# Splitting the state stage's products in three, moving delta and the gates' copies, and reordering the opening of a fused transformer kernel

## The edit

The opening's step `abs` is taken apart into `abs` (absolute values and their sum, ScalarE), `sum` (over the partitions, TensorE), `cut` (threshold and first comparison, VectorE) and `quant` (second comparison, VectorE), and these are put between the steps of the first norm. In the state stage the groups of `xdt`, `xbc` and `mo` are issued as three parts of four matmuls in three units that follow one another, with what empties the bank in the fourth unit; a side item of three parts starts only in the second unit of a round (u = 1). The four `du` (delta and delta times x) join the step of the logarithms (`dtl`). ScalarE's copy of a gated block becomes a step of its own, `ghi`, one unit behind `gate`, and `glo` comes one unit later than it did.

```diff
-def use(step, out):
-    return [step], [out]
+def use(step, out, parts=1):
+    return [[step + ((v,) if parts > 1 else ())] for v in range(parts)] + [[out]]
 
 def dt_side(ch):
-    side = [([("xc2", ch, m)], None) for m in range(4)]
-    side += [use(("xdt", ch), ("dts", ch)), use(("xbc", ch), ("bct", ch)), use(("trb", ch), ("btx", ch))]
+    side = [[[("xc2", ch, m)]] for m in range(4)]
+    side += [use(("xdt", ch), ("dts", ch), 3), use(("xbc", ch), ("bct", ch), 3), use(("trb", ch), ("btx", ch))]
     for m in range(4):
-        side += [use(("dt", ch, m), ("dta", ch, m)), ([("dte", ch, m)], None)]
-    side += [([("dtl", ch)], None)] + [([("du", ch, m)], None) for m in range(4)]
+        side += [use(("dt", ch, m), ("dta", ch, m)), [[("dte", ch, m)]]]
+    side += [[[("dtl", ch)] + [("du", ch, m) for m in range(4)]]]
 
 def leave_side():
-    side = [use(("mo", 0, i), ("mox", 0, i)) for i in range(TC)]
+    side = [use(("mo", 0, i), ("mox", 0, i), 3) for i in range(TC)]
...
-        for late, x in ((SUM + 1, "gate"), (SUM + 2, "glo")):
+        for late, x in ((SUM + 1, "gate"), (SUM + 2, "ghi"), (SUM + 3, "glo")):
...
         if held:
-            out += held
-            held = None
-        if side and (side[0][1] is None or u in (1, 2, 3, 6)):
-            now, held = side.pop(0)
-            out += now
+            out += held.pop(0)
+        elif side and (len(side[0]) == 1 or u == 1 or (len(side[0]) == 2 and u in (2, 3, 6))):
+            held = list(side.pop(0))
+            out += held.pop(0)
...
 def steps():
-    out = [("load",), ("abs", 0)]
-    out += [x for seg in norm_steps(0, 0) for x in seg]
-    out += [("abs", 1), ("const",)]
+    stat0, stat1, rstd, nrm0, nrm1, tr, xn0, xn1 = (seg[0] for seg in norm_steps(0, 0))
+    out = [("load",), ("abs", 0), stat0, stat1, ("sum", 0), rstd, ("cut", 0), ("abs", 1), nrm0, nrm1, tr, ("quant", 0), xn0, xn1,
+           ("sum", 1), ("cut", 1), ("quant", 1), ("const",)]
...
# TensorE: one part of xdt or xbc (mo likewise, 256 columns wide)
+                    t = group(bank7(x, ch)[0:n, :], [q for k in range(4) for q in three([w[:, k, c0:c0 + n] for w in X3], [w[:, k, :] for w in XC2])][4 * v:4 * v + 4],
+                              start=v == 0, stop=v == 2)
...
# ScalarE
-                elif x == "gate":
+                elif x == "ghi":
```

More of the change, by code:

```diff
@@ L338, in enter_steps @@
     yield [("silu", ch)]
-def use(step, out):
-    return [step], [out]
+def use(step, out, parts=1):
+    return [[step + ((v,) if parts > 1 else ())] for v in range(parts)] + [[out]]
 def dt_side(ch):
-    side = [([("xc2", ch, m)], None) for m in range(4)]
-    side += [use(("xdt", ch), ("dts", ch)), use(("xbc", ch), ("bct", ch)), use(("trb", ch), ("btx", ch))]
+    side = [[[("xc2", ch, m)]] for m in range(4)]
+    side += [use(("xdt", ch), ("dts", ch), 3), use(("xbc", ch), ("bct", ch), 3), use(("trb", ch), ("btx", ch))]
     for m in range(4):
-        side += [use(("dt", ch, m), ("dta", ch, m)), ([("dte", ch, m)], None)]
-    side += [([("dtl", ch)], None)] + [([("du", ch, m)], None) for m in range(4)]
+        side += [use(("dt", ch, m), ("dta", ch, m)), [[("dte", ch, m)]]]
+    side += [[[("dtl", ch)] + [("du", ch, m) for m in range(4)]]]
     return side + [use(("tru", ch, i), ("dut", ch, i)) for i in range(TC)]
 def leave_side():
-    side = [use(("mo", 0, i), ("mox", 0, i)) for i in range(TC)]
+    side = [use(("mo", 0, i), ("mox", 0, i), 3) for i in range(TC)]
     for seg in norm_steps(5, 0):
[L360 to L363, removed]
+        side.append([[x] for x in seg] if seg[0][0] == "tr1" else [seg])
     return side
@@ L371, in dt_alone @@
         yield [("xc2", 0, m)]
-    for x in (("xdt", 0), ("xbc", 0), ("dts", 0), ("bct", 0), ("dt", 0, 0), ("dt", 0, 1), ("dta", 0, 0), ("trb", 0), ("dt", 0, 2), ("dta", 0, 1),
+    for x in (*(("xdt", 0, v) for v in range(3)), *(("xbc", 0, v) for v in range(3)), ("dts", 0), ("bct", 0), ("dt", 0, 0), ("dt", 0, 1), ("dta", 0, 0), ("trb", 0), ("dt", 0, 2), ("dta", 0, 1),
               ("dte", 0, 0), ("btx", 0), ("dt", 0, 3), ("dta", 0, 2), ("dte", 0, 1), ("dta", 0, 3), ("dte", 0, 2), ("dte", 0, 3), ("dtl", 0)):
@@ L390, in state_steps @@
     pairs = [(ch, n) for ch in range(NCH) for n in range(0, DN, 2)]
-    held = None
+    held = []
     out = [("bringC", 0, 1)]
     n_units = len(units)
-    for k in range(n_units + SUM + 3):
+    for k in range(n_units + SUM + 4):
         u = k % 8
@@ L415, in state_steps @@
         if held:
-            out += held
-            held = None
-        if side and (side[0][1] is None or u in (1, 2, 3, 6)):
-            now, held = side.pop(0)
-            out += now
+            out += held.pop(0)
+        elif side and (len(side[0]) == 1 or u == 1 or (len(side[0]) == 2 and u in (2, 3, 6))):
+            held = list(side.pop(0))
+            out += held.pop(0)
         yield out
         out = []
-    yield held or []
+    for last in held:
+        yield last
     assert not any(sides)
@@ L523, in build @@
         asum = sig("s_abs", of("abs"))
-        qsum = sig("s_abs_sum", of("abs"))
-        wq = sig("s_wquant", of("abs"))
+        qsum = sig("s_abs_sum", of("sum"))
+        wq = sig("s_wquant", of("quant"))
         con = sig("s_const", [()])
@@ L615, in build @@
         xcd = sig("s_xc2", of("xc2"))
-        xdd, xbd2 = sig("s_xdt", of("xdt")), sig("s_xbc", of("xbc"))
+        xdd, xbd2 = (sig(n_, [x[1:2] for x in plan if x[0] == w and x[2] == 2]) for n_, w in (("s_xdt", "xdt"), ("s_xbc", "xbc")))
         dth, dtl = sig("s_dt_hi", of("dts")), sig("s_dt_lo", of("dts"))
@@ L636, in cmd @@
             return (cmb_ if n % 2 else cma).at(ch, n, m)
-        gth, gtl = sig("s_gate_hi", of("gate")), sig("s_gate", of("glo"))
+        gth, gtl = sig("s_gate_hi", of("ghi")), sig("s_gate", of("glo"))
         gtu = sig("s_gate_u", of("gate"))
-        mod, mox = sig("s_mo", of("mo")), sig("s_mo_x", of("mox"))
+        mod, mox = sig("s_mo", [x[1:3] for x in plan if x[0] == "mo" and x[3] == 2]), sig("s_mo_x", of("mox"))
         mol, mlx = sig("s_mol", [(i,) for i in range(TC)]), sig("s_mol_x", [(i,) for i in range(TC)])
@@ L923, in tensor_program @@
             for x, *a in plan:
-                if x == "abs":
+                if x == "sum":
                     i, = a
@@ L1203, in tensor_program @@
                     group(bank(k % 4), [q for kk_ in range(2) for q in three([w[:, kk_, m * P:m * P + P] for w in W3], xn(kk_, ch))]).then_inc(*ind.inc(ch, m))
[L1204 to L1215, removed]
+                elif x in ("xdt", "xbc"):
+                    ch, v = a
+                    if v == 0:
+                        if x == "xdt" and ch == 0:
+                            pe.wait_ge(*mws.at(4))
+                            pe.wait_ge(*xno.at(4, 1, 1))
+                        claim7(x, ch)
+                        pe.wait_ge(*xcd.at(ch, 3))
+                    c0, n = (0, P) if x == "xdt" else (P, 64)
+                    t = group(bank7(x, ch)[0:n, :], [q for k in range(4) for q in three([w[:, k, c0:c0 + n] for w in X3], [w[:, k, :] for w in XC2])][4 * v:4 * v + 4],
+                              start=v == 0, stop=v == 2)
+                    if v == 2:
+                        t.then_inc(*(xdd if x == "xdt" else xbd2).inc(ch))
                 elif x == "dt":
@@ L1278, in tensor_program @@
                 elif x == "mo":
[L1279 to L1283, removed]
+                    _, i, v = a
+                    if v == 0:
+                        wait7("mo", 0, i)
+                        if i == 0:
+                            pe.wait_ge(*gtl.at(0, 3))
+                    t = group(bank(7)[:, 0:D], [q for k in range(4) for q in three([y[:, k, i * P:i * P + P] for y in XC2], [w[:, k, :] for w in P3])][4 * v:4 * v + 4],
+                              start=v == 0, stop=v == 2)
+                    if v == 2:
+                        t.then_inc(*mod.inc(0, i))
                 elif x == "mol":
@@ L1297, in build @@
                   "dt": ("dta", dab), "trb": ("btx", btc), "tru": ("dut", dut)}
-        early7 = [x for x in plan if x[0] in after7 and x[1] == 0 and (x[0] in ("xdt", "xbc", "dt", "trb", "tru") or x in (("spB", 0, 1), ("spC", 0, 0)))]
-        ring7 = [x for x in plan if x[0] in after7 and x not in early7 and x[0] not in ("xn",)]
+        fills = [x[:-1] if x[0] in ("xdt", "xbc", "mo") else x for x in plan if x[0] in after7 and (x[0] not in ("xdt", "xbc", "mo") or x[-1] == 0)]
+        early7 = [x for x in fills if x[1] == 0 and (x[0] in ("xdt", "xbc", "dt", "trb", "tru") or x in (("spB", 0, 1), ("spC", 0, 0)))]
+        ring7 = [x for x in fills if x not in early7 and x[0] not in ("xn",)]
         def bank7(*here):
@@ L1306, in emptied @@
             out, done = after7[name]
-            assert plan.index((out, *key)) < plan.index(here)
+            assert plan.index((out, *key)) < plan.index(here if here in plan else here + (0,))
```

(12 more changed lines are left out.)

## What the kernel has to compute

```python
x = x + 0.5 * ffn(layernorm(x))         # weights cut to -1, 0, 1
x = x + attention(layernorm(x))
x = x + 0.5 * ffn(layernorm(x))
x = x + 0.5 * experts(layernorm(x))
x = x + mamba(layernorm(x))
x = x + 0.5 * experts(layernorm(x))

def absmean_quant(w):                   # ffn
    scale = mean(abs(w))
    return sign(w) * (abs(w) >= scale * 0.7)

# mamba: DI = 512 channels, DN = 16 states, DR = 128
x_dbl = x_conv @ x_proj.T               # dt_low (128), Bm (16), Cm (16)
delta = softplus(dt_low @ dt_proj.T + bias)
h[l] = exp(delta * A) * h[l-1] + delta * Bm * x_conv      # for each channel and state
y = sum_n(h * Cm) + x_conv * D
out = (y * silu(z)) @ out_proj.T
```

## Where the time went without the edit

| what | value |
|---|---|
| median of 3 runs | 969.37 us (968.88 to 972.72) |
| the profiled execution | 972.23 us, span 970.6 us |
| granted TensorE clock, mean | 0.848 of full speed |
| TensorE busy | 726.0 us (75%) |
| VectorE busy | 597.2 us (62%) |
| ScalarE busy | 370.5 us (38%) |
| GpSimd busy | 346.0 us (36%) |

### Its profile

One profiled execution on the slowest core, in us unless ns is written; L12 is line 12 of the kernel. 1 busy time (PEld: TensorE's weight loads), 2 busy tenths in 40 slices (PEclk: granted clock), 3 DMA queues, 4 the chain that ended last, 5 costly groups with the idle time before them and its releaser, 6 DMA issues. The chain is left out here.

```text
span 970.6 us, 11119 instructions
## 1 busy us (share of the span) xinstructions
PE 726.0 (75%) x3706; PEld 497.3 (51%) x3706; DVE 597.2 (62%) x1012; ACT 370.5 (38%) x753; POOL 346.0 (36%) x422
## 2 busy tenths in 40 slices
PE   1975688788889597869529478599768888666991
PEld 1764545344432576758427345355435454455880
DVE  4963545656740494734266776698886999763233
ACT  3321034334674232123215645766443555120330
POOL 2122123211111120526610044467654677125362
PEclk9988687679995797879859879899989999867996
DMA  4848124020000551156220000000023000103435
GB/s 166 277 60 116 22 36 67 2 34 2 1 1 1 236 195 34 67 175 183 105 78 0 1 0 1 0 1 1 1 96 164 0 1 1 34 16 117 132 121 173
DMA packets 37640, 65.98 MB, mean 68 GB/s; under 512 B 11618, under 2 KB 27618, under 8 KB 35954
## 3 DMA queue, kind: packets, MB, share of 16 engines
q1 hardware_dynamic: 33074, 52.89, 19.5%
q0 software_dynamic: 4512, 12.39, 3.5%
HBM read 39.65 MB, written 21.69 MB: 63 GB/s over the span
## 5 line engine op out<-in xcount | busy, mean ns | idle before, releaser
L1277 PE MATMUL PS<-FB,C 128*128 128x512 f32 x256 | 136.9, 635 | 5.3 <-DVE FB L1927 4.9
L1372 ACT ACTIVATE FA<-PS 128x512 f32<-128x512 f32 (+3 forms) x192 | 80.3, 497 | 71.5 <-PE PS L1048 70.9
L2053 POOL TENSOR_TENSOR FB<-FB,RBF 128x512 f32<-128x512 f32 x51 | 65.8, 1290 | 86.9 <-DVE FB L1918 86.9
L2004 POOL TENSOR_SCALAR_AFFINE_SELECT FA<-FA 128x128 f32<-128x128 f32 x128 | 36.1, 292 | 133.0 <-ACT FA L1372 131.0
L514 PE MATMUL PS<-C,FB 128*128 128x128 f32 x250 | 44.8, 303 | 50.5 <-DVE FB L1582 30.6
L2034 POOL DMA_INDIRECT GY<-FB x62 | 60.7, 979 | 53.1 <-DVE FB L1814 21.9
L1650 DVE TENSOR_REDUCE FA<-PS 128x2 f32<-128x1024 f32 (+2 forms) x64 | 67.4, 1086 | 12.0 <-PE PS L1027 11.7
L1048 PE MATMUL PS<-RA 64*128 64x512 f32 (+3 forms) x192 | 64.5, 490 | 7.8 <-ACT FA L1372 6.2
L514 PEld LDWEIGHTS PS<-C,FB 128*128 128x128 f32 x250 | 35.5, 157 | 61.7 <-DVE FB L1582 31.7
L1171 PE MATMUL PS<-WE,FB 128*128 x248 | 61.9, 394 | 0.0
L2044 POOL TENSOR_TENSOR FB<-WE,FB 128x512 f32<-128x512 f32 x32 | 43.5, 1359 | 48.3 <-ACT FB L1480 48.3
(11 more groups left out here) (264 smaller groups left out, 1625.7 us busy)
## 6 DMA issues: line engine op xcount, KB each, us to landing
WE<-in_wr SPq DMA_DIRECT2D x8, 1536.0 KB, 11.2
FB<-GX SPq DMA_DIRECT2D x14, 520.0 KB, 3.8
RA<-RA SPq DMA_DIRECT2D x48, 128.0 KB, 4.9
FB<-GY SPq DMA_DIRECT2D x8, 512.0 KB, 5.8
GX<-GX SPq DMA_DIRECT2D x1, 4030.0 KB, 27.5
GX<-FA SPq DMA_DIRECT2D x1, 3968.0 KB, 16.2
FA<-in_w SPq DMA_DIRECT2D x2, 1024.0 KB, 7.1
FA<-in_qkvo SPq DMA_DIRECT2D x1, 1536.0 KB, 20.1
```

The costliest lines, as they stand in the source:

```text
L1277: pe.matmul(bank(m), ident, shc[k % 4], start=n == 0, stop=n == DN - 1).then_inc(*yad.inc(ch, n, m))
L1372: act.activation(PT[n % 12][:, c0:], bank(4 + ring_no[(x, *a)] % 3)[:, c0:], ACT.Exp, scale=0.25).then_inc(*exd.inc(*a))
L2053: pool.tensor_tensor(shc[k % 4], sh[k % 5], Cs[(stc.no[ch, n] - 1) % 2], ALU.mult).then_inc(*cma.inc(ch, n, m))
```

## Forecast, written ahead of the run

The prediction took the three places touched to be bound by waiting rather than full engines, with VectorE setting the state stage's pace. Gains of 5 + 6.5 + 6 + 6 = 23.5 us, less 2, gave 948 us, range 941 to 957.

## On the chip

The kernel now needs 1.5% less time.

The kernel after the change takes 956.95 us (median of 4 runs, 953.59 to 962.06), the kernel before 971.05 us in the same comparison (4 runs, 968.88 to 974.32): ratio 0.9849 with the 95% interval 0.9813 to 0.9884, so 14.1 us less. Its profiled execution took 962.06 us (span 960.5 us), the slowest of its four.

What follows compares the result with a forecast made beforehand.

Steps and rivals of the forecast that it cites:

- collisions: Whole kernel: 2 us taken off the summed gain for new collisions, none of them named.
- the term of 6 us for the products in parts: State stage: three parts hide some work, 1.5 us for each of two projections, 1 us for each of four output products.
- the term for the gates: State stage: later copy removes four VectorE waits of 1.31 us, about 5 us, and 1 more ending the second half.
- the opening: Kernel start: reordered steps bring the first up product from 22.51 to near 17.5 us, everything behind it about 5 us earlier.
- Delta behind the logarithms: State stage, VectorE: logarithms and deltas together take about 6.5 us instead of 13.3, a gain of 6 to 7 us.

## Looking back

### Why the prediction came near and where its sum failed

**The outcome.** The change makes the kernel 14.1 us faster (971.05 to 956.95 us, ratio 0.9849, interval 0.9813 to 0.9884). I had forecast 948 us, 21.4 us below the 969.37 us measured then, from a sum of 23.5 us less 2 for collisions, and a range of 941 to 957 us. The time measured lies at the very edge of that range, and that it lies inside is partly luck: the term of 6 us for the products in parts was not there at all, and the term for the gates came out 3 us larger than I had it.

The main cause is in the state stage, where VectorE sets the pace, and there it is the gates: ScalarE's copy of a gated block, which waited for VectorE's gate, no longer stands ahead of the next exponential. Putting the copy back lengthened the scans concerned by 9.0 us and the kernel by 8.0 us (964.97 us, ratio 0.9927, interval 0.9890 to 0.9963). The whole stretch from the first scan to the last went from 271.0 to 258.1 us: 5.4 us in scans 0 to 60, with the projections and delta, 6.3 us in scans 60 to 72 and 2.7 us behind scan 124, both with gates, and 1.6 us lost in between, with the output products. Another 4.9 us come from the opening, and 3.2 us were lost ahead of the first scan.

**The opening: right in size, one overlap wrong.** I said that VectorE's cutting of the first weights and ScalarE's late absolute values hold back the first up product, that it would start near 17.5 us instead of 22.5, and that 5 us would reach the end. It starts at 17.45 us. With the new opening alone the kernel took 969.27 us against 973.72 us (ratio 0.9958, interval 0.9925 to 0.9992). In the profiled execution of the changed kernel this gain seemed lost again in the attention, but with the opening alone the gain was still 3.63 us behind it. I also said that the quantization of 2.35 us fills the wait for the reciprocal deviation. It is the first comparison (9.99 us, 1.29 us long) that stands there, and VectorE still idles 0.94 us behind it; the quantization (13.85 us, 2.34 us long) runs while TensorE turns the normed input.

**Delta behind the logarithms: the place right, the sum not closed.** I said 6.5 us, from two things: the 4.43 us in which VectorE idled during two table loads and four logarithms, and operations at up to 1.66 us beside GpSimd against 0.69 us without it. Both went away: with delta spread over four units again, rows of 1.42 and 1.67 us came back with an idle time of 4.40 us, and the scans around it took 7.3 us longer. The profile shows this; the timed ratio of that kernel, 0.9860 (0.9825 to 0.9894), does not separate it from the changed kernel. But the 7.3 us hold for the changed kernel's starts of side work. With each group of twelve matmuls in one unit again, and a new piece of side work allowed to start in the unit that empties the last one's bank (the old starts), delta behind the logarithms shortened scans 20 to 36 by 3.8 us only (39.45 to 35.67 us), since the scans behind it then waited 1.62, 1.70 and 0.60 us for inputs from TensorE, which had idled for 5.73 us during the deltas and then made its transposes first, for a part of the time at the lower clock (0.50). I had left that wait out.

Of the Trainium skill, the page "GPSIMD Engine Reference", section "Specifications", says that GpSimd and VectorE share their SBUF interfaces and contend when a VectorE instruction has two inputs in SBUF. The delta operations have two, and the trace agrees, 1.67 against 0.69 us for the same operation. The page "ScalarE: Activation LUTs", section "What ACT_TABLE_LOAD costs", puts a table load at about 1283 ns with a drain of about 1380 ns on top. This case's trace has 1.28 us for each of the two loads. The instruction ahead of the first load ended 0.02 us before it and the first logarithm starts 0.02 us behind it, so that no drain shows there, and the measurement decides (ScalarE in the timeline of the kernel after):

```profile
650.42 0.20 ACT L1522 ACTIVATE SM<-FB 128x1 f32<-128x1 f32 x1
650.64 1.28 ACT L1476 ACT_TABLE_LOAD   x1
651.94 2.19 ACT L1476 ACTIVATE FB<-FB 128x512 f32<-128x512 f32 x4
654.15 1.28 ACT L1516 ACT_TABLE_LOAD   x1
```

**The gates: the mechanism right, the size too small.** I said that the later copy removes four waits of 1.31 us and about 1 us at the end of the second half, 6 us in all. Putting the copy back lengthened the scans around the first half's gates by 6.3 us and the last four scans by 2.7 us, 9.0 us together. What I had not counted is the operation behind the copy: moved away from GpSimd's product it takes 0.68 us in most rows instead of 1.40 us. And the gates of the second half held back the scans too, not only the products behind them.

**The products in three parts: wrong.** This is the step that failed. I said that three parts hide some of the work and that this is worth about 6 us: 1.5 us for each of two projections and 1 us for each of four output products. The runs show no gain. With the groups back in one unit and the old starts, and delta, gates and opening as changed, the stretch from the first to the last scan took 256.3 us against 258.1 us, and the kernel was no slower (ratio 0.9827, interval 0.9791 to 0.9863). For the output products the loss is shown at the full granted clock: the 40 scans that hold them and the norm behind them took 80.4 us in parts and 78.8 us in the kernel before. An output product in parts costs 2.7 us of VectorE's time, in one unit 2.2 us (8.8 us for four). The engine's order explains it: TensorE works its list in order, and the next scan's input is queued behind a part, so that VectorE idled 1.68 and 0.50 us for one product in parts and 2.63 us for one in a piece. With the old starts all four products in one piece fit into one round and left VectorE idle for 2.63 and 2.81 us together.

**The collision: near in size, but not foreseen.** I took off 2 us for collisions without naming one. It was this: three parts are three steps also ahead of the first scan, where two lists of steps are woven together one by one. Four added steps moved the second half's last four convolution steps on VectorE ahead of the split on which delta hangs. With only those steps joined again the first scan came 60.7 us behind the last statistics instead of 64.0 (62.6 to 64.0 in the five kernels with that weave, by the granted clock), which is 1.9 to 3.3 us. The kernel took 955.47 us, too near to 956.95 us for the times to show it.

**What stays open.** The gains found by undoing one step at a time, 7.3 and 9.0 us, do not add up to the 12.9 us of the stretch, because the steps act on each other: delta is worth 7.3 us with the new starts and 3.8 us with the old. Read scan by scan, the stretch of the kernel with groups in one unit, the old starts, delta and the gates adds up: 271.0 us less 1.7 (scans 0 to 20, where the clock was higher), 3.8 (delta), 7.2 and 2.7 (gates), plus 0.7 (a lower clock in scans 84 to 88) is the 256.3 us measured. What the parts cost or gave in the two projections is not settled: the first 60 scans took 121.0 to 123.7 us with parts and 119.2 to 123.6 us without, at granted clocks from 0.92 to 0.95. Nor is it shown why the 40 scans with the output products took 83.5 us with groups in one unit where none could start in the unit that empties the last bank, and 79.5 us where it could.

### What to carry to other kernels

Where an in-order engine is the neighbour of the one that sets the pace, look for an instruction in its list that waits for the pace-setter and stands ahead of work that the pace-setter needs next: putting that copy one unit later was worth 9.0 us here. Put side work of the pace-setter where it waits anyway and where its neighbour on the same memory is idle: up to 7.3 us here, but only 3.8 us in the order of side work of the kernel before, where the next scans then waited for TensorE. Cutting a long group of matmuls into parts did not help here, since a part too stood ahead of the next critical product. Where steps are woven one by one, more steps change an order that nobody meant to change.

### What the runs showed of the hardware

The attention's stretch (from the statistics ahead of its second half to those behind it) varied by 9.9 us between profiled executions, from 225.70 to 235.62 us, though none of the changes touches its order. TensorE's records in the stretches, by length, busy time (matmuls), granted clock and DMA; first the kernel after:

```profile
89.00:325.00 236.00, 193.47 (x1104) 0.75 0.13 19
```

then the opening alone:

```profile
90.00:321.00 231.00, 188.77 (x1104) 0.78 0.13 19
```

and the groups in one unit with the new starts:

```profile
89.00:315.00 226.00, 181.81 (x1104) 0.81 0.14 20
```

The three have the same 1104 recorded matmuls, and the order of the lengths is that of the granted clock. The clock has two levels, 1.2 and 2.4 GHz, so a mean of 0.75 against 0.81 of full speed is a different share of time at the lower one. It made the profiled execution after look as if the opening's 4.9 us had been given back; in the six other executions with the new opening the attention took 225.70 to 232.07 us. The same difference is as large as any single piece of this change, so one execution's total says little here. The distance between the same instructions says much where it ran at full clock: the four scans from 112 to 116 took 7.21 us before and 7.20 us after. Where the clock fell it says less: scans 4 to 8, in the same order, took 6.81 us at a granted clock of 0.75 and 5.67 us at 1.00.
